# The end of a fused sandwich-block kernel re-ordered: own bank for the last W2 product, moments behind each sum, last sequence in halves

## What was changed

Eight things are different.

1. The W2 product of step 18 (the last sequence, in both layers) goes into PSUM bank 3 instead of 7. It waits for the second of the three gates `u` of that sequence instead of for the addition of the sequence before.
2. At the start of the second layer's attention, TensorE's wait for all 16 counts of `stream` moves from tile step 4 to tile step 2, ahead of the transposes and scores there.
3. In the last layer, VectorE takes the moments of sequences 13, 14 and 15 directly behind their additions, one step earlier than before, and what lets it overwrite `mv` is now GpSimd's reading of it (`e_var`) instead of the finished scalars (`e_scal`), in the loop too.
4. GpSimd gets one more wait in `root_of`, and a new order in the steps 17 and 18; the steps 19 to 21 of it are gone.
5. The last sequence has scalars of its own (`l_rstd`, `l_nb`).
6. Its tiles 0 and 1 are scaled by ScalarE and added by GpSimd, its tiles 2 and 3 are scaled and added by VectorE.
7. The addition of sequence 14 moves from GpSimd to VectorE.
8. The last sequence is stored in two halves, so there are 17 stores.

```diff
...
         e_v, e_nm, e_rstd, e_nb = (sb(n, [P, TILES]) for n in ("e_v", "e_nm", "e_rstd", "e_nb"))
+        l_rstd, l_nb = (sb(n, [P, TILES]) for n in ("l_rstd", "l_nb"))
         mv = sb("mv", [P, TILES, 2])
...
             "f_const", "f_diff", "f_sum", "f_sq", "f_read", "f_sq2", "f_v", "f_veps", "f_lnd", "f_seed", "f_y", "mom_read"))
+        late_sum, late_scaled = sem("late_sum"), sem("late_scaled")
         w1_hi, w1_lo, hn_scaled = sem("w1_hi"), sem("w1_lo"), sem("hn_scaled")
...
+        def w2_bank(n):
+            return 3 if n == SEQS + 2 else 7
...
+        def end_scalars(r):
+            return (l_rstd, l_nb) if isinstance(r, int) and r == SEQS - 1 else (e_rstd, e_nb)
...
-            for s in range(SEQS):
+            last = SEQS - 1
+            for s in range(last - 1):
                 sp.wait_ge(e_sum, s + 1)
                 nc.sync.dma_start(out_v[s], seq_rows(x1, s)).then_inc(stored, 16)
-            sp.wait_ge(stored, 16 * SEQS)
+            sp.wait_ge(late_sum, 1)
+            nc.sync.dma_start(out_v[last - 1], seq_rows(x1, last - 1)).then_inc(stored, 16)
+            sp.wait_ge(e_sum, last)
+            nc.sync.dma_start(out_v[last][:, 0:2, :], x1[:, last * TILES:last * TILES + 2, :]).then_inc(stored, 16)
+            sp.wait_ge(late_sum, 2)
+            nc.sync.dma_start(out_v[last][:, 2:TILES, :], x1[:, last * TILES + 2:NT, :]).then_inc(stored, 16)
+            sp.wait_ge(stored, 16 * (SEQS + 1))
...
                     if l + 1 == DEPTH:
-                        if on(n, 6):
-                            r = s - 6
-                            pool.wait_ge(e_scaled, r + 1)
-                            nc.gpsimd.tensor_tensor(seq_rows(x1, r), seq_rows(x1, r), seq_rows(xf, r), ALU.add).then_inc(e_sum, 1)
-                        if on(n, 4):
-                            r = s - 4
-                            pool.wait_ge(e_mv, r + 1)
-                            nc.gpsimd.tensor_tensor(e_v[:, :], mv[:, :, 1], eps_t[:, :], ALU.add)
-                            nc.gpsimd.tensor_tensor(e_nm[:, :], mv[:, :, 0], minus_one[:, :], ALU.mult).then_inc(e_var, 1)
-                            pool.wait_ge(e_var, r + 1)
-                            if past(n, 5):
-                                pool.wait_ge(e_scaled, r)
-                            nc.gpsimd.tensor_tensor(e_rstd[:, :], e_v[:, :], minus_half[:, :], ALU.pow).then_inc(e_root, 1)
-                            pool.wait_ge(e_root, r + 1)
-                            nc.gpsimd.tensor_tensor(e_nb[:, :], e_nm[:, :], e_rstd[:, :], ALU.mult).then_inc(e_scal, 1)
+                        if on(n, 6) and n != SEQS + 2:
+                            total(s - 6)
+                        if n is None or n <= SEQS:
+                            if on(n, 4):
+                                root_of(s - 4, past(n, 5))
+                        elif n == SEQS + 1:
+                            root_of(s - 4, True)
+                            total(s - 5)
+                        else:
+                            total(s - 5)
+                            root_of(s - 4, True)
+                            root_of(s - 3, False)
+                            pool.wait_ge(e_scaled, SEQS)
+                            rows = slice(NT - TILES, NT - 2)
+                            nc.gpsimd.tensor_tensor(x1[:, rows, :], x1[:, rows, :], xf[:, rows, :], ALU.add).then_inc(e_sum, 1)
+                def total(r):
+                    pool.wait_ge(e_scaled, r + 1)
+                    nc.gpsimd.tensor_tensor(seq_rows(x1, r), seq_rows(x1, r), seq_rows(xf, r), ALU.add).then_inc(e_sum, 1)
+                def root_of(r, again):
+                    pool.wait_ge(e_mv, r + 1)
+                    rstd, nb = end_scalars(r)
+                    if not isinstance(r, int) or r:
+                        pool.wait_ge(e_scal, r)
+                    nc.gpsimd.tensor_tensor(e_v[:, :], mv[:, :, 1], eps_t[:, :], ALU.add)
+                    nc.gpsimd.tensor_tensor(e_nm[:, :], mv[:, :, 0], minus_one[:, :], ALU.mult).then_inc(e_var, 1)
+                    pool.wait_ge(e_var, r + 1)
+                    if again:
+                        pool.wait_ge(e_scaled, r)
+                    nc.gpsimd.tensor_tensor(rstd[:, :], e_v[:, :], minus_half[:, :], ALU.pow).then_inc(e_root, 1)
+                    pool.wait_ge(e_root, r + 1)
+                    nc.gpsimd.tensor_tensor(nb[:, :], e_nm[:, :], rstd[:, :], ALU.mult).then_inc(e_scal, 1)
...
                 step(Tile(l, SEQS - 1, TILES + 1))
-                seq_steps(pool, 2, 6 if l + 1 == DEPTH else 3, ffn, lambda k: step(Tile(l + 1, 0, k)) if l + 1 < DEPTH else None)
+                seq_steps(pool, 2, 3, ffn, lambda k: step(Tile(l + 1, 0, k)) if l + 1 < DEPTH else None)
...
                     if l + 1 == DEPTH and on(n, 5):
-                        r = s - 5
-                        act.wait_ge(e_scal, r + 1)
-                        for i in range(TILES):
-                            rows = xf[:, r * TILES + i, :]
-                            last = nc.scalar.activation(rows, rows, ACT.Identity, bias=e_nb[:, i:i + 1], scale=e_rstd[:, i:i + 1])
-                        last.then_inc(e_scaled, 1)
+                        rows_scaled(s - 5, TILES)
+                    if l + 1 == DEPTH and n == SEQS + 2:
+                        rows_scaled(s - 4, TILES)
+                        rows_scaled(s - 3, 2)
+                def rows_scaled(r, tiles):
+                    act.wait_ge(e_scal, r + 1)
+                    rstd, nb = end_scalars(r)
+                    for i in range(tiles):
+                        rows = xf[:, r * TILES + i, :]
+                        last = nc.scalar.activation(rows, rows, ACT.Identity, bias=nb[:, i:i + 1], scale=rstd[:, i:i + 1])
+                    last.then_inc(e_scaled, 1)
...
                 nc.scalar.preload_act_table_set("gelu_and_others")
-                seq_steps(act, 2, 5 if l + 1 == DEPTH else 2, whole, beside)
+                seq_steps(act, 2, 3 if l + 1 == DEPTH else 2, whole, beside)
...
                                 in1=gl[c][0:rows, :], op0=ALU.add, op1=ALU.mult).then_inc(u_ready, 1)
-                    if l + 1 == DEPTH and on(n, 4):
-                        r = s - 4
-                        dve.wait_ge(stream, SEQS + g - 3)
-                        if past(n, 5):
-                            take_wait()
-                            dve.wait_ge(e_scal, r)
-                        spread(lambda i: xf[:, r * TILES + i, :], e_st, r).then_inc(e_mv, 1)
+                    if l + 1 == DEPTH and on(n, 4) and (n is None or n <= SEQS):
+                        end_moments(s - 4, past(n, 5))
                     if on(n, 3):
...
                         nc.vector.tensor_tensor(seq_rows(xf, s - 3), seq_rows(xf, s - 3),
-                                                ps[:, 7, :].rearrange("p (t d) -> p t d", t=TILES), ALU.add).then_inc(stream, 1)
+                                                ps[:, w2_bank(n), :].rearrange("p (t d) -> p t d", t=TILES), ALU.add).then_inc(stream, 1)
+                    if l + 1 == DEPTH and n in range(SEQS, SEQS + 3):
+                        end_moments(s - 3, True)
+                    if l + 1 == DEPTH and n == SEQS + 3:
+                        end_rows()
                     if n == 3:
...
+                def end_moments(r, again):
+                    dve.wait_ge(stream, SEQS * DEPTH + r + 1)
+                    if again:
+                        take_wait()
+                        dve.wait_ge(e_var, r)
+                    spread(lambda i: xf[:, r * TILES + i, :], e_st, r).then_inc(e_mv, 1)
+                def end_rows():
+                    r = SEQS - 2
+                    dve.wait_ge(e_scaled, r + 1)
+                    nc.vector.tensor_tensor(seq_rows(x1, r), seq_rows(x1, r), seq_rows(xf, r), ALU.add).then_inc(late_sum, 1)
+                    dve.wait_ge(e_scal, SEQS)
+                    for i in range(2, TILES):
+                        rows = xf[:, NT - TILES + i, :]
+                        last = nc.vector.tensor_scalar(rows, rows, l_rstd[:, i:i + 1], l_nb[:, i:i + 1], ALU.mult, ALU.add)
+                    last.then_inc(late_scaled, 1)
+                    dve.wait_ge(late_scaled, 1)
+                    rows = slice(NT - 2, NT)
+                    nc.vector.tensor_tensor(x1[:, rows, :], x1[:, rows, :], xf[:, rows, :], ALU.add).then_inc(late_sum, 1)
...
                     return
-                if t.at(4) and t.layer:
-                    pe.wait_ge(stream, SEQS * (t.layer + 1))
                 if o.there():
...
                     behind_values()
+                if t.at(2) and t.layer:
+                    pe.wait_ge(stream, SEQS * (t.layer + 1))
                 if t.at(2) and not t.layer:
...
                             for i in range(TILES):
-                                last = mm(ps[:, 7, i * P:(i + 1) * P], u[0:HC, c, i * P:(i + 1) * P], w2_s[:, c, :],
```

(3 more changed lines are left out.)

## The program it belongs to

```python
x = L0_attn_x                                   # (16, 512, 128)
x = x + layernorm(retention(layernorm(x)))
x = x + layernorm(ffn_ref(layernorm(x)))

def _layer(x, ...):                             # ffn_ref: this twice
    ...                                         # qkv, rotary, local attention
    x = x + o @ wo
    h = shift_token(x)
    h = (h - mu) / sqrt(var + 1e-05) * lg + lb
    h = h @ w1 + b1
    a, g = split(h, 2)
    h = a * gelu(g)
    x = x + h @ w2 + b2
    return x
```

## Baseline

| | |
|---|---|
| time, median of 3 runs | 1443.01 us (1441.96 to 1446.94) |
| the profiled execution | 1445.59 us, span 1443.8 us |
| mean granted TensorE clock | 0.984 of full speed |
| TensorE matmul (PE) busy | 1355.1 us (94%) |
| ScalarE (ACT) busy | 1214.1 us (84%) |
| VectorE (DVE) busy | 1095.7 us (76%) |
| GpSimd (POOL) busy | 1044.9 us (72%) |
| PE in the last of 40 slices | 6 tenths busy |
| stores of the output | 16 of 256.0 KB, 2.3 us each from issue to landing |

### Profiler output for the unedited kernel

One profiled execution on the slowest core, in us unless ns is written; L12 is line 12 of the kernel. 1 busy time (PEld: TensorE's weight loads), 2 busy tenths in 40 slices (PEclk: granted clock), 3 DMA queues, 4 the chain that ended last, 5 costly groups with the idle time before them and its releaser, 6 DMA issues.

```text
span 1443.8 us, 44283 instructions
## 1 busy us (share of the span) xinstructions
PE 1355.1 (94%) x14991; PEld 1098.8 (76%) x15023; DVE 1095.7 (76%) x3157; ACT 1214.1 (84%) x3929; POOL 1044.9 (72%) x981
## 2 busy tenths in 40 slices
PE   7987999999999999989998999999999999989996
PEld 6975777777777777777886777777777777777785
DVE  6867788888888888865546888888888888874664
ACT  5767899999999999975665999999999999985685
POOL 5888878887878788772323777887888788782575
PEclk9999999999999999999999999999999999998998
DMA  5101111111111111101001211111111111100102
GB/s 161 42 12 38 34 36 40 38 34 36 40 36 33 37 39 40 34 13 35 1 0 25 55 37 33 44 33 40 33 44 33 36 33 44 33 20 1 30 29 59
DMA packets 48078, 52.01 MB, mean 36 GB/s; under 512 B 6188, under 2 KB 32784, under 8 KB 48016
## 3 DMA queue, kind: packets, MB, share of 16 engines
q1 hardware_dynamic: 45280, 48.65, 13.0%
q10 hardware_dynamic: 2736, 2.58, 0.6%
HBM read 9.26 MB, written 4.19 MB: 9 GB/s over the span
## 4 chain that ended last, share of the span: by engine, by line
PE 60%; ACT 23%; issue 7%; DVE 5%; POOL 2%; DMA 1%; ACTq 0%; SPq 0%; POOLq 0%; DVEq 0%
ACT prob L674 14%; PE ps L1661 9%; PE ps L1521 9%; PE ps L1558 8%; PE ps L1533 7%; PE ps L1681 5%; PE ps L1584 5%; PE ps L1599 4%; PE ps L1634 4%; ACT va L738 3%; ACT sq L692 3%; ACT kT L732 2%; PE ps L1550 2%; PE ps L1615 2%; DMA x<-in_x_dram 1%
## 5 line engine op out<-in xcount | busy, mean ns | idle before, releaser
L674 ACT ACTIVATE prob<-ps,smax 128x128 f32<-128x128 f32 x1024 | 365.8, 390 | 6.4 <-DVE smax L1205 6.4
L1211 DVE TENSOR_TENSOR sT<-ps,tab 128x512 f32<-128x512 f32 x512 | 326.3, 679 | 44.0 <-ACT sq L692 41.9
L492 POOL TENSOR_TENSOR prob<-prob,rsum 128x512 f32<-128x512 f32 x256 | 266.5, 1042 | 104.2 <-DVE rsum L1197 104.1
L477 POOL TENSOR_TENSOR qk_sum<-sT 128x1024 f32<-128x1024 f32 x128 | 302.5, 2363 | 51.2 <-DVE sT L1211 50.2
L1521 PE MATMUL ps<-wqkv_hl,hT 128*128 128x512 f32 x1152 | 331.4, 414 | 1.6 <-DVE u L1318 1.1
L485 POOL TENSOR_TENSOR qk_sum<-qk_sum,rn 128x512 f32<-128x512 f32 x256 | 262.0, 1045 | 67.9 <-DVE rn L1265 62.9
L674 ACT ACTIVATION_READ_ACCUMULATOR prob<-ps,smax 128x1 f32 x1024 | 235.9, 230 | 0.0
L1521 PEld LDWEIGHTS ps<-wqkv_hl,hT 128*128 128x128 f32 x1152 | 198.6, 190 | 30.3 <-issue 2.2
L1205 DVE TENSOR_REDUCE smax<-ps 128x4 f32<-128x512 f32 x256 | 175.1, 684 | 48.6 <-PE ps L1558 46.4
L683 ACT ACTIVATE pT<-ps 128x512 f32<-128x512 f32 x256 | 161.2, 630 | 41.7 <-PE ps L1533 39.6
L1533 PE MATMUL ps<-id_f,prob 128*128 128x128 f32 x1024 | 166.6, 286 | 9.0 <-POOL prob L492 6.5
(11 more groups left out here) (198 smaller groups left out, 2480.6 us busy)
## 6 DMA issues: line engine op xcount, KB each, us to landing
vb<-va SPq DMA_DIRECT2D x224, 128.0 KB, 2.2
xpair<-xf SPq DMA_DIRECT2D x64, 128.0 KB, 2.0
x<-in_x_dram SPq DMA_DIRECT2D x16, 256.0 KB, 2.8
out_dram<-x SPq DMA_DIRECT2D x16, 256.0 KB, 2.3
wqkv_s<-in_wqkv_dram SPq DMA_DIRECT2D x1, 768.0 KB, 4.8
wqkv_s<-in_wqkv_dram ACTq DMA_DIRECT2D x1, 768.0 KB, 4.1
w_s<-in_w_dram ACTq DMA_DIRECT2D x2, 341.0 KB
rot_s<-in_rot_dram SPq DMA_DIRECT2D x1, 512.0 KB, 6.0
```

Of the source, the lines that this page charges most:

```text
L477: nc.gpsimd.tensor_tensor(qk_sum[:, :, :], qk_c[:, :, :], qk_s[:, :, :], ALU.add).then_inc(summed, 1)
L492: nc.gpsimd.tensor_tensor(part, part, rsum[:, a * PAIRS:(a + 1) * PAIRS].unsqueeze(2).to_broadcast([P, PAIRS, P]), ALU.mult).then_inc(pn_r ...
L674: last = nc.scalar.activation(prob[:, j, :], ps[:, 3 + a, i * P:(i + 1) * P], ACT.Exp, bias=smax[:, j:j + 1], accum_out=psum_p[:, j:j + 1])
L1211: return nc.vector.tensor_tensor(dst[:, w, :].rearrange("p a (h d) -> p a h d", d=DH)[:, :, :, to:to + n], ps[:, w, :].rearrange("p a (h d ...
```

## Expected

TensorE was taken to set the pace until about 1428 us, then a chain through the last sequences, where alone time is won. 2.5 + 1.4 - 0.4 = 3.5 us (0.24%) gave 1439.5 us, range 1437.0 to 1442.0.

## On the chip

The edit hardly moved the run time (-0.43%).

The two kernels ran in turns, 22 times each: 1445.71 us before and 1440.01 us after in the median. The ratio is 0.9957, with a 95% interval from 0.9947 to 0.9967. The change makes the kernel faster by some tenths of a per cent.

The account below looks back on a forecast made before the run.

Parts of the forecast that it names:

- The bank: Last W2 product, at the program's end: with bank 3 it waits for the second gate, so it and its sum come 2.7 us earlier.
- the moments of sequence 13: Near the program's end: these moments should fit into the 2.55 us in which VectorE waits ahead of the last gates.
- 1.4 us less for the halves: Scale and add of the last sequence: 1.65 and 1.26 us in a row become halves, 1.4 us less.
- 0.4 given back: Last sequence: VectorE's half starts after its addition of sequence 14, and two stores leave one queue in a row, costing 0.4 us.
- the earlier wait of TensorE at the layers' border: Between the layers: should be free, as the last sum ends at 775.35 and the transposes start at 777.07, released by GpSimd.
- the unlikely case: Second layer's FFN: GpSimd's added wait or new code layout costs 0.5 us in twelve steps, about 1445.5 us; slower has chance 0.04.
- the earlier moments: Last sequence: moments wait for GpSimd to read those of sequence 14, start near 1432.45, and win 2.5 us.
- a time within 0.3%: Whole program: the outcome given chance 0.64, against 0.32 for faster by over 0.3% and 0.04 for slower.

## Afterwards

### Why the prediction was right on the path and a little short on the size

**Main cause.** The kernel became faster because the chain of the closing layer norm through the last sequences got shorter. In the end stretch, from the start of the last sequence's W1 matmuls to the end of the program in the trace, the kernel after takes 19.16 us against 23.02: 3.86 us or 0.27% less. About half, 1.90 us, comes from taking the last moments earlier and re-ordering GpSimd's and VectorE's work; scaling, adding and storing the last sequence in halves gives 1.2 to 1.3 us, and the new bank 0.7. The pieces of the re-ordering weren't tried one by one. Each kernel of the table ran on the chip, and its end stretch is read from one trace (that of the kernel after from two: 19.16 and 19.11 us):

| kernel | end stretch | gain |
|---|---|---|
| before | 23.02 us | |
| new bank for the last W2 product alone | 23.05 us | 0.0 |
| early moments and new order on GpSimd and VectorE alone | 21.12 us | 1.90 |
| the same with the halves | 19.90 us | 3.12 |
| the same with the bank, without the halves | 20.46 us | 2.56 |
| all of it | 19.16 us | 3.86 |

The times of whole executions give the same order. Lines through the runs of each kernel (time against mean granted clock, without one run at a clock of 0.932) give, at a clock of 0.985 and against the kernel before on the same chip, 0.1, 1.7 and 2.7 us for the first three kernels with a change, and on a second chip 2.8 and 3.1 us for the last two; each is uncertain by some 0.4 us.

**The bank.** The prediction said that, with a PSUM bank of its own, the last W2 product starts when the second gate `u` is ready and comes 2.7 us earlier. It came 2.75 us earlier. It also said that this isn't all won, because the moments then wait for GpSimd. They did: 0.70 us between their sum and their start, which was 0.04 us after GpSimd's reading of the moments of sequence 14. The runs sharpen this. With another bank for the product and nothing else changed but the wait at the layers' border that it needs, the end stretch stayed at 23.05 us, because the last moments still waited for GpSimd's scalars of sequence 14: the product ended 2.68 us earlier, its sum was there 0.60 us earlier, and the last moments started as late as before (14.18 us into the stretch). TensorE's 2.70 us of idle time ahead of the product were the most visible gap of the end and not what set it. Only with the moments freed does the bank give 0.74 us (0.66 without the halves).

**Moments.** Predicted: the moments of sequence 13 fit into VectorE's wait ahead of the last gates. They did: the wait shrank from 2.55 to 1.15 us, and the gates weren't later. Predicted: the last moments start 2.5 us earlier, behind GpSimd's addition of sequence 13, which was put at 1430.7 to 1431.95 us. Measured: 2.73 us; the addition ended at 1434.24, which is 1431.88 on the time scale of the kernel before. The prediction allowed 0.5 us between this addition and the last moments; it was 0.35 (1434.24 to 1434.59).

**Scale, add and store.** Predicted: 1.4 us less for the halves, 0.4 given back, so 1.0. Measured: 1.23 us from the last scalars to the end of the span (5.75 to 4.52). The scaling and the addition of the half on ScalarE and GpSimd took 1.31 us less (0.88 and 0.72 us instead of 1.65 and 1.26), and only 0.08 us were given back. VectorE's late start isn't what gives back: with the last product left in bank 7, where VectorE had finished the addition of sequence 14 before the last scalars were there, it was 4.46 us from the scalars to the end, so its share is at most 0.06 us. The two stores left the queue 0.42 us apart, at 1439.52 and 1439.94, but from the last issue to the end it is 2.36 us for the half sequence (1439.94 to 1442.3) where it was 2.70 for the whole one (1441.10 to 1443.8).

**The rest of the program.** Predicted: the earlier wait of TensorE at the layers' border is free, and GpSimd's added wait costs 0.5 us in each FFN step only in the unlikely case. The kernel before with these waits alone, VectorE's changed one included, measured 0.9996 of before (0.9985 to 1.0006), so an effect between 2.2 us less and 0.9 us more can't be told from none; by the lines at a clock of 0.985 it is 0.8 us slower, and what that is stays open. From one of the last W2 products to the next it is 7.3 us in the traces before, after and with these waits alone, so the 0.5 us in each step aren't there.

**The step that was short: the size.** The prediction added up 2.5 us for the earlier moments, 1.4 for the halves and 0.4 given back to 3.5 us, 0.24%. The traces show 2.73 for the moments, 1.23 for the halves with what they give back, and 0.10 lost between moments and scalars: 3.86 us. The term that was most off is the 0.4 us given back, which measured 0.08. The prediction gave 64% to a time within 0.3%, and the first 22 runs of each kernel gave 0.43% less (0.33 to 0.53%), some 6 us, on the other side of that line.

That the forecast time, 1439.5 us, lies within 0.5 us of the measured 1440.01 is in part luck. It was counted from 1443.01 us, the median of three runs; the kernel before measured 1445.71 when it ran in turns with the kernel after. The start was 2.7 us too low and the gain 2.2 us too small, and the two errors almost cancel.

The prediction priced only one execution's chain. The time of an execution moves with the granted clock, which in the traces falls in up to four stretches (90 to 160, 640 to 710, 768 to 790 and 1290 to 1370 us). None of them belongs to the re-ordered end; the last two hold some of the moved and changed waits, whose effect the kernel with the waits alone bounds. The runs of the kernel after lie between 1444 us at a mean clock of 0.980 and 1433 us at 0.992, some 0.8 to 0.9 us for each 0.001. Two executions of the kernel after and one of the kernel before with the new waits lost the same clock in all four and reached the end stretch at 1423.14, 1423.09 and 1423.36 us. So by these traces what the change does besides the waits is worth 0.3 us at most outside the end. Run again on one chip, both kernels at a mean clock of 0.985, the ratio was 0.9974, and its interval (0.9959 to 0.9989) holds the 0.27% of the traces. What the 2 us on top of it in the first comparison were isn't shown, since the clocks of the first runs of the kernel before aren't on record, except for one. The chip isn't on record there either, and it matters: by the lines through its runs the kernel before takes 1444.7 us at a mean clock of 0.985 on one chip and 1442.7 us on another.

One part of it can belong to the change. In the kernel before, TensorE idles 2.7 us ahead of the last W2 product. In its profiled execution the clock stayed, and the product took 2.94 us. In the profiled execution of the kernel before with the new waits alone, with the same idle time, the granted clock was 0.64 over the next 4.7 us: the product took 4.57 us, and the stretch was 23.94 us instead of 23.0. The kernel after has no such gap (0.21 us) and took 2.9 us for the product in both its traces. How often the kernel before meets this is open, since only its profiled execution shows the clock by stretch; it explains 0.9 us of an execution that has it. The Trainium skill, "TensorE: Matmul & The Clock Gate", section "What's actually happening", states that the array's clock has two levels and that recent activity decides which of them is granted. The stretch here agrees: the clock was 0.50 from 1434 to 1436 us and 1.00 until 1433, where the idle time ended, so 0.64 is a mean of the two levels, and it stands behind idle time.

### What to carry to other kernels

At the end of a pipelined program several engines hand the last items round a ring; a gap on the busiest engine says little there. Ask what the gap's work would hand over to, and whether that is free: here a product 2.7 us earlier was worth nothing alone and 0.74 us after the ring was loosened. When the effect is a few us in 1440, measure it in the traces from a fixed instruction to the end, and set runs side by side on one chip and at equal granted clock: between mean clocks of 0.980 and 0.992 this program's time moved by ten us.

### What the runs showed of the hardware

- The same idle time, 2.70 us, ahead of the same 24 matmuls left the clock at full speed in one execution (the kernel before; they took 2.94 us) and at a mean of 0.64 over the next 4.7 us in another (the kernel before with the new waits; 4.57 us).
- VectorE's addition of 128x256 floats from two SBUF operands took 0.43 us when it was nearly over before GpSimd began (with the last product in bank 7: 1432.01 to 1432.44, GpSimd from 1432.33), and 0.89 us when it started 0.11 us behind GpSimd's addition of the same size (the kernel after; 0.90 us in its second trace): it ended 0.28 us after GpSimd's (1439.77 against 1439.49), though each works on rows of its own. The Trainium skill, "SBUF — State Buffer", section "SBUF: two separate sides", states that the two engines share a pair of ports under an exclusive lock when VectorE reads two SBUF operands and GpSimd reads too, and that the second one blocks. The traces agree that the second one is held up. An addition that ran wholly behind GpSimd's would have ended 0.43 us after it and not 0.28; GpSimd's times in a trace are rough, so this isn't settled. It cost at most the 0.06 us named above, since the second store left the queue 0.42 us behind the first, as it also did where its half had long been ready.
- Two stores issued by one queue left it 0.42 us apart, both where the second half was ready before the first store (1433.08 and 1433.50) and where it became ready 0.25 us behind it (1439.52 and 1439.94).
